# Moving two dense node layers one stage later in a four-layer graph network: relation layer beside the second convolution, update layer beside attention, first convolution alone

### What does this kernel compute?

```python
x = _layernorm(x + gcn(x))          # two graph convolutions, 64 -> 128 -> 64, relu between
x = _layernorm(x + attention(x))    # edge softmax (gelu scores) per destination, plus x @ res_W + res_b
x = _layernorm(x + relations(x))    # edge softmax over 10 relation weights, edge features of width 64
x = _layernorm(x + messages(x))     # edge MLP, sum per destination, then an update MLP 128 -> 128 -> 64
```

### Which lines change?

The first convolution loses its dense layer, and two of its PSUM tiles (`a_hidden_t`, `a_conv_t`) get a second bank. The second convolution carries the dense relation layer in place of the update layer, and `b_rows_t` gets a second bank. Attention carries the dense update layer in a slim form: one bank for its sums and one for its hidden values, the two halves of the hidden layer computed one after the other in that bank. To make room, attention's `t_rows_t` goes from two banks to one, and its softmax shares are kept in SBUF (`own_share`) and no longer in two PSUM banks. The data volumes and the arithmetic stay the same.

```diff
-            self.sum_t = [pb(c, f"{tag}_sum_t{h}", [P, 512]) for h in range(2)]
+            self.deep = 1 if slim else 2
+            self.sum_t = [pb(c, f"{tag}_sum_t{h}", [P, 512]) for h in range(self.deep)]
             if mlp:
-                self.hidden_t = pb(c, "n_hidden_t", [P, 2, 512])
+                self.hidden_t = pb(c, "n_hidden_t", [P, 512] if slim else [P, 2, 512])
                 self.hidden = sb(c, "n_hidden", [P, 2, 2, 512])
             if layer == "relations":
                 self.hidden_t = pb(c, "n_hidden_t", [P, 512])
...
         def sums(self, n):
-            return self.sum_t[n % 2][:, :].rearrange("p (g j d) -> p g j d", g=2, d=D)
+            return self.sum_t[n % self.deep][:, :].rearrange("p (g j d) -> p g j d", g=2, d=D)
...
+        def project_half(self, pe, odd, lag):
+            def at_turn(n):
+                pe.wait_ge(self.copied[n], self.copied.done(n))
+                if odd:
+                    pe.wait_ge(self.bent[n], self.bent.part(n, 1))
+                elif n >= 1:
+                    pe.wait_ge(self.bent[n - 1], self.bent.done(n - 1))
+                k = slice(odd * D, odd * D + D)
+                nc.tensor.matmul(self.hidden_t[:, :], u_w1_2[k, :], self.turned_s[k, n % 4, :], start=True, stop=True).then_inc(self.projected[n], 1)
+            return at_turn, lag, BLOCKS
+
+        def bend_half(self, act, odd, lag):
+            def at_turn(n):
+                act.wait_ge(self.projected[n], self.projected.part(n, odd + 1))
+                if n >= 2:
+                    act.wait_ge(self.summed[n - 2], self.summed.done(n - 2))
+                nc.scalar.activation(self.hidden[:, n % 2, odd, :], self.hidden_t[:, :], ACT.Relu, bias=u_b1[:, 0:1]).then_inc(self.bent[n], 1)
+            return at_turn, lag, BLOCKS
...
             if not self.gcn:
-                if n >= 2:
-                    pe.wait_ge(self.ready[n - 2], self.ready.done(n - 2))
-            to, rows_s = self.sum_t[n % 2], self.turned_s[:, n % 4]
+                if n >= self.deep:
+                    pe.wait_ge(self.ready[n - self.deep], self.ready.done(n - self.deep))
+            to, rows_s = self.sum_t[n % self.deep], self.turned_s[:, n % 4]
             hidden = self.hidden[:, n % 2] if self.layer in ("relations", "update") else None
...
     def first_conv_phase():
         with ExitStack() as c:
-            nodes = Nodes(c, "relations")
...
             rows_t = [pb(c, f"a_rows_t{h}", [P, EDGE_BLOCK]) for h in range(2)]
-            hidden_t = pb(c, "a_hidden_t", [P, EDGE_BLOCK])
-            conv_t = pb(c, "a_conv_t", [P, TILES, D])
+            hidden_t = [pb(c, f"a_hidden_t{h}", [P, EDGE_BLOCK]) for h in range(2)]
+            conv_t = [pb(c, f"a_conv_t{h}", [P, TILES, D]) for h in range(2)]
...
                         for t in range(TILES):
-                            if t == TILES // 2 and n >= 5:
-                                pool.wait_ge(nodes.ready[n - 5], nodes.ready.done(n - 5))
+                            if t == TILES // 2 and n >= 4:
+                                pool.wait_ge(scanned[n - 4], scanned.done(n - 4))
...
-                    over_turns((store_nodes, 7, BLOCKS), (store, 7, BLOCKS), (load, 0, BLOCKS), (load_nodes, 0, BLOCKS), (load_rooted, 3, BLOCKS),
+                    over_turns((store, 7, BLOCKS), (load, 0, BLOCKS), (load_rooted, 3, BLOCKS),
                                (by_groups(load_flags), 0, BLOCKS))
-                    nodes.wait_stored(sp)
...
                         pe.wait_ge(root_in[n // GROUP], root_in.done(n // GROUP))
-                        if n >= 1:
-                            pe.wait_ge(bent[n - 1], bent.done(n - 1))
-                        nc.tensor.matmul(hidden_t[:, :], split9[:, V_B1:V_B1 + HID], root[:, (n // GROUP) % 2, place_of(n)], start=True, stop=False)
+                        if n >= 2:
+                            pe.wait_ge(bent[n - 2], bent.done(n - 2))
+                        nc.tensor.matmul(hidden_t[n % 2][:, :], split9[:, V_B1:V_B1 + HID], root[:, (n // GROUP) % 2, place_of(n)], start=True, stop=False)
                         pe.wait_ge(scanned[n], scanned.done(n))
-                        nc.tensor.matmul(hidden_t[:, :], w1_2[:, :], scan[:, n % 2, :], start=False, stop=True).then_inc(projected[n], 1)
+                        nc.tensor.matmul(hidden_t[n % 2][:, :], w1_2[:, :], scan[:, n % 2, :], start=False, stop=True).then_inc(projected[n], 1)
...
                         pe.wait_ge(bent[n], bent.done(n))
-                        if n >= 1:
-                            pe.wait_ge(conv_made[n - 1], conv_made.done(n - 1))
+                        if n >= 2:
+                            pe.wait_ge(conv_made[n - 2], conv_made.done(n - 2))
                         for t in range(TILES):
-                            last = nc.tensor.matmul(conv_t[:, t, :], hidden[:, n % 2, t * P:(t + 1) * P], w2_cen[:, 0:D], start=True, stop=True)
+                            last = nc.tensor.matmul(conv_t[n % 2][:, t, :], hidden[:, n % 2, t * P:(t + 1) * P], w2_cen[:, 0:D], start=True, stop=True)
...
-                    over_turns((sum_nodes, 2, BLOCKS), (convolve, 3, BLOCKS), (project_nodes, 1, BLOCKS), (turn, 1, BLOCKS),
-                               (turn_nodes, 0, BLOCKS), (project, 2, BLOCKS))
+                    over_turns((convolve, 3, BLOCKS), (turn, 1, BLOCKS), (project, 2, BLOCKS))
...
-                    over_turns((bend, 3, BLOCKS), (squares_nodes, 2, BLOCKS), (roots_nodes, 2, BLOCKS), (bend_nodes, 1, BLOCKS),
-                               (copy_nodes, 0, BLOCKS))
+                        nc.scalar.activation(hidden[:, n % 2, :], hidden_t[n % 2][:, :], ACT.Relu).then_inc(bent[n], 1)
+
+                    over_turns((bend, 2, BLOCKS))
...
-                    over_turns((powers_nodes, 2, BLOCKS), (scale_conv, 3, BLOCKS), (add_terms, 3, BLOCKS), (invert_nodes, 2, BLOCKS),
-                               (scale_nodes, 2, BLOCKS), (sum_up, 1, BLOCKS), (scale, 0, BLOCKS))
+                    over_turns((scale_conv, 3, BLOCKS), (add_terms, 3, BLOCKS), (sum_up, 1, BLOCKS), (scale, 0, BLOCKS))
...
     def second_conv_phase():
         with ExitStack() as c:
-            nodes = Nodes(c, "update")
+            nodes = Nodes(c, "relations")
             norm = SlotNorm(c, eased=True)
...
-            rows_t = pb(c, "b_rows_t", [P, EDGE_BLOCK])
+            rows_t = [pb(c, f"b_rows_t{h}", [P, EDGE_BLOCK]) for h in range(2)]
...
-                        if n >= 1:
-                            pe.wait_ge(scanned[n - 1], scanned.done(n - 1))
+                        if n >= 2:
+                            pe.wait_ge(scanned[n - 2], scanned.done(n - 2))
                         for t in range(TILES):
-                            last = nc.tensor.transpose(rows_t[:, t * P:(t + 1) * P], rows[:, n % 4, t, :], ident[:, :])
+                            last = nc.tensor.transpose(rows_t[n % 2][:, t * P:(t + 1) * P], rows[:, n % 4, t, :], ident[:, :])
                         last.then_inc(turned[n], 1)
...
@@ -1903,7 +1886,8 @@
         X = CHUNK + 11
         RING, SCANS = X + 4, X + 4
         with ExitStack() as c:
-            soft = Softmax(c, CHUNK, False, True)
+            nodes = Nodes(c, "update", slim=True)
+            soft = Softmax(c, CHUNK, False, False)
             norm = SlotNorm(c)
...
-            rows_t = [pb(c, f"t_rows_t{h}", [P, EDGE_BLOCK]) for h in range(2)]
+            rows_t = pb(c, "t_rows_t", [P, EDGE_BLOCK])
...
+                    over_turns((store_nodes, 5, BLOCKS), (load, 0, BLOCKS), (load_nodes, 0, BLOCKS), (load_soft, 0, BLOCKS), soft.after(11, soft.store_betas, sp),
+                               (load_betas, X, BLOCKS), (store, X + 5, BLOCKS))
                     norm.wait_stored(sp)
+                    nodes.wait_stored(sp)
...
-                        if n >= 2:
-                            pe.wait_ge(scanned[n - 2], scanned.done(n - 2))
+                        if n >= 1:
+                            pe.wait_ge(scanned[n - 1], scanned.done(n - 1))
                         for t in range(TILES):
-                            last = nc.tensor.transpose(rows_t[n % 2][:, t * P:(t + 1) * P], rows[:, n % 3, t, :], ident[:, :])
+                            last = nc.tensor.transpose(rows_t[:, t * P:(t + 1) * P], rows[:, n % 3, t, :], ident[:, :])
                         last.then_inc(turned[n], 1)
...
                     def turn_shares(eng, k):
-                        soft.turn_shares(eng, k, weighed, (k - 1) * CHUNK - 1)
-                    over_turns((turn, 1, BLOCKS + X), (add_up, X + 2, BLOCKS), (match, 2, BLOCKS),
+                        soft.turn_shares(eng, k, soft.total_entered, k)
...
+                    over_turns((turn, 1, BLOCKS + X), nodes.project_half(pe, 0, 1), (add_up, X + 2, BLOCKS), (match, 2, BLOCKS),
+                               (sum_nodes, 2, BLOCKS), nodes.project_half(pe, 1, 1), (turn_nodes, 0, BLOCKS),
```

(64 more changed lines are left out.)

10 lines of the change are left out of this document (removed).

### What does the profiler show before the change?

How to read it: one execution, slowest core, us unless ns; L and a number is a source line. 1 busy time by engine, 2 the same in 40 slices (tenths; PEclk the granted TensorE clock), 3 DMA queues, 4 the chain that set the end, 5 groups by cost and what they waited for, 6 DMA issues and landing times. The chain is left out here.

```text
span 6293.1 us, 80161 instructions
## 1 busy us (share of the span) xinstructions
PE 5180.0 (82%) x25341; PEld 3315.2 (53%) x25341; DVE 3326.4 (53%) x6936; ACT 1899.6 (30%) x3531; POOL 2657.3 (42%) x2761
## 2 busy tenths in 40 slices
PE   6899998888889999638888579999999867777776
PEld 1266666666666677405556435555555534444443
DVE  9755555455544444435555358777787622222222
ACT  0055554333333333201111014444444311121121
POOL 0144443555544444445451403233222056666665
PEclk9899998899989999855555588888888677777777
DMA  1177676677654554323342223333333122212221
GB/s 31 43 213 220 209 215 189 162 175 180 173 145 133 135 136 131 93 49 92 80 98 57 53 72 93 88 87 90 85 87 83 28 65 54 53 45 52 53 53 25
DMA packets 1124519, 649.11 MB, mean 103 GB/s; under 512 B 907542, under 2 KB 940589, under 8 KB 1124104
## 3 DMA queue, kind: packets, MB, share of 16 engines
q1 hardware_dynamic: 1036296, 555.84, 32.5%
q0 software_dynamic: 87808, 88.16, 7.0%
HBM read 384.69 MB, written 261.63 MB: 103 GB/s over the span
## 5 line engine op out<-in xcount | busy, mean ns | idle before, releaser
L2146 POOL DMA_INDIRECT r_got<-x_table,slot_idx x392 | 396.2, 1011 | 1073.4 <-DVE r_rows L2340 794.8
L1047 POOL DMA_INDIRECT o_rows<-in_x_dram,dst_idx x392 | 371.0, 946 | 670.6 <-POOLq L347 266.0
L1488 POOL DMA_INDIRECT b_rows<-h_table,slot_idx x392 | 370.7, 946 | 436.4 <-DVE n_res L1021 314.6
L2591 DVE TENSOR_TENSOR_SCAN m_both<-m_keep,m_both,m_rows_t 128x512 f32<-128x512 bf16 x97 | 124.1, 1280 | 811.2 <-remote 460.6
L2464 POOL DMA_INDIRECT out_dram<-s_res,put_out x392 | 390.8, 997 | 355.9 <-DVE s_res L1241 222.3
L1931 POOL DMA_INDIRECT t_got<-x_table,slot_idx x392 | 371.1, 947 | 384.6 <-DVE t_rows L2041 236.3
L1305 POOL DMA_INDIRECT a_got<-node_table,src_idx x392 | 373.3, 952 | 365.5 <-DVE n_res L1021 203.8
L2238 PE MATMUL r_source_t<-r_masked,rel_pair 64*128 64x512 f32 x980 | 525.6, 687 | 0.0
L2240 PE MATMUL r_own_t<-r_masked,rel_pair 64*128 64x512 f32 x980 | 525.4, 687 | 0.0
L1007 DVE TENSOR_REDUCE n_power<-n_square 128x8 f32<-128x512 f32 x294 | 200.9, 683 | 609.6 <-issue 321.0
L2456 POOL DMA_INDIRECT m_rows<-x_table,slot_idx x392 | 377.5, 963 | 340.3 <-POOLq L2136 221.1
(11 more groups left out here) (390 smaller groups left out, 12965.8 us busy)
## 6 DMA issues: line engine op xcount, KB each, us to landing
x_table<-n_res SPq DMA_DIRECT2D x196, 256.0 KB
n_rows<-x_table SPq DMA_DIRECT2D x196, 256.0 KB
x_table<-s_res SPq DMA_DIRECT2D x294, 128.0 KB
node_table<-n_wide SPq DMA_DIRECT2D x98, 272.0 KB
h_table<-n_conv SPq DMA_DIRECT2D x98, 256.0 KB
x_table<-s_res SPq DMA_DIRECT2D x98, 256.0 KB
r_feats<-in_edge_attr_dram SPq DMA_DIRECT2D x390, 64.0 KB
n_rows<-in_x_dram SPq DMA_DIRECT2D x97, 256.0 KB
```

What stands on the lines that cost most here:

```text
L1047: nc.gpsimd.indirect_dma_start(out=rows[:, n % 4, t, :], out_offset=None, in_=x, in_offset=bass.IndirectOffsetOnAxis(ap=dst_idx[:, n * TIL ...
L1488: nc.gpsimd.indirect_dma_start(out=rows[:, n % 4, t, 0:D], out_offset=None, in_=h_table, in_offset=bass.IndirectOffsetOnAxis(ap=slot_idx[: ...
L2146: nc.gpsimd.indirect_dma_start(out=got[:, n % RING, t, :], out_offset=None, in_=x2_table, in_offset=bass.IndirectOffsetOnAxis(ap=slot_idx[ ...
```

### How long did it take before?

| what | value |
|---|---|
| time, median of 3 runs | 6283.97 us (6279.2 to 6299.29) |
| profiled execution, its time | 6295.01 us |
| profiled execution, its span | 6293.1 us |
| mean granted TensorE clock | 0.818 |
| busy: TensorE matmul, VectorE, ScalarE, GpSimd | 82%, 53%, 30%, 42% |
| gathers of the first convolution start | 1088.2 to 1787.2 us |
| gathers of the second convolution start | 1819.3 to 2594.3 us |
| gathers of attention start | 2628.1 to 3350.0 us |

### What happened to the run time?

Slower: a run takes 14.3% more time than it did.

The changed kernel takes 7183.05 us (7168.52 to 7194.45, 8 runs) where the kernel before takes 6286.78 us (6270.26 to 6299.29, 8 runs): ratio 1.1427, 95% interval 1.1408 to 1.1445.

| stage | before, us | after, us | difference |
|---|---|---|---|
| up to the first convolution | 1088.2 | 1093.1 | +5 |
| first convolution | 731.1 | 649.8 | -81 |
| second convolution | 808.8 | 716.6 | -92 |
| attention | 905.6 | 1984.8 | +1079 |
| relations and messages | 2759.4 | 2746.9 | -12 |

A forecast was written before the change was run, and what follows sets the result against it. Limits: GpSimd held back by the dense layer's rows in the first convolution, TensorE in the second and, with waits, in attention. 6284 - 175 - 140 + 430 + 30 = about 6430 us, range 6190 to 6680.

The forecast's parts named there:

- first convolution alone: First convolution without the dense layer: a turn falls from 7.2 us to 5.0 to 5.6, saving 175 us.
- second convolution with the relation layer: Second convolution: the relation layer replaces the update layer, a turn falls from 8.0 to 6.5 us, saving 140 us.
- attention's first 25 turns: Attention's starting turns: some 25 of them hide most of the update layer's work, losing only 30 us.
- attention behind them: Attention's other 73 turns: each grows from about 7.4 to 13.3 us, 73 x 5.9 = 430 us lost.
- the mixed clock: Attention: TensorE's clock stays mixed, as the message stage's 0.78 where TensorE waits, giving a turn of 13.3 us.
- if the clock stayed low: Attention: with TensorE stuck at the low clock, the whole time would pass 6700 us; no separate chance given.
- The update layer's own work: Attention: the update layer adds about 4.6 us of TensorE at full clock, or 9 at half.
- the sum for a full clock: Attention at full clock through wider matmuls: loss only 73 x 3.5 = 255 us, time 6225 us; faster overall had 0.30.
- The wait that the prediction feared: Attention: each turn TensorE waits for squares, powers, weights and scan, about 2.7 us after its last work.

The follow-up runs named there:

- the kernel with the same order of work: Changed kernel with attention's scan ahead of the powers in VectorE's order and the second hidden half directly behind the score matmul in TensorE's: 7147.93 us.

### Why was the prediction right in direction and wrong in size?

The prediction was 6430 us, slower, with 6190 to 6680 as its range; the kernel took 7183.05 us. It was built from stage terms:

| term of the sum | predicted, us | measured, us |
|---|---|---|
| first convolution alone | -175 | -81 |
| second convolution with the relation layer | -140 | -92 |
| attention's first 25 turns | +30 | +265 |
| attention behind them | +430 | +814 |

Of the 753 us by which the sum fell short, 384 lie in attention behind its starting turns, 235 in these turns, and 142 in the two convolutions; the other stages were 8 us shorter.

**The main cause, which was found: the update layer's matmuls are paid in full, at 1.2 GHz, in the stage where TensorE was already the limit.** In the changed kernel TensorE works back to back in attention, 17.8 us a turn with no wait, at a granted clock of 0.51, and attention grew from 906 to 1985 us. TensorE's busy time in it grew by 1076 us and its idle time by 3. The update layer's own part of such a turn is 10.9 us (the two halves of its hidden layer 2 x 2.01, sums 5.84, transposes 1.0), and 98 x 10.9 = 1068 us, close to the measured +1079. With the update layer left out and everything else kept, the kernel took 6067.05 us, and attention 894 us. Beside the second convolution the same matmuls had run at a clock near 1.00, and their narrow sums took 262 ns each where they now take 385.

**The step that failed most was the clock.** The prediction put a turn of attention at 10.9 us at full clock, at 13.3 at the mixed clock that it expected (0.78, as in the message stage), and let the time pass 6700 us if the clock stayed low. The last came true: the clock was 0.51, and the steady part took 1355 us for 73 turns, 18.6 us a turn. By its own terms the low level gives 7.4 us for attention's turn, 9 for the update layer and 2.7 of waiting, 19.1 us. The mixed clock was carried over from a stage with other matmuls. In attention the trace of the kernel before had already shown TensorE 93% busy at 0.52; that reading, a busy engine that stays at the low level, was the one to carry on, since nothing in the change took those matmuls away.

**The update layer's own work was sized too small as well.** The prediction gave it 4.6 us of TensorE a turn at full clock and 9 at half; the traces show about 5.8 and 10.9. In the kernel before, its five groups of matmuls add up to 617 us in the second convolution, 6.3 us a turn, where the prediction had counted the two largest of them, at 4.1. So its turn of 10.9 us at full clock, with 2.7 us of waiting in it, came out close partly by luck: with VectorE's scan put ahead of the update layer's powers, two turns in a row at 2.4 GHz measured 10.2 us each, of which TensorE worked 9.5. (Two slips changed little: the sum for a full clock, 6225 us, leaves out the prediction's own 30 us for the starting turns, and 53 gathers were read where the row counts 54.)

**That the clock is a cause and not a by-product** is shown by two runs. Two more full-array matmuls in each of attention's turns (and two in the first convolution's), so only more work, made the kernel 206 us faster than the same kernel without them (6886.71 against 7092.68 us): attention at 0.79 in place of 0.53, and 1685 us in place of 1927. And feeding the hidden halves through all 128 rows, half of the weights zero, with the same instructions and columns, made it 278 us faster than the kernel with the same order of work (6870.38 against 7147.93 us): attention at 0.71 in place of 0.54, and 1653 us in place of 1950. Neither brought the clock to 1.00 throughout, so what the low clock costs in all was not measured; it is at least the 297 us that attention gained in the second of them. An estimate from two turns without a long wait, 17.5 us at 1.2 GHz and 10.2 at 2.4, both with the scan ahead of the powers, is 98 x 7.3 = 715 us.

**The wait that the prediction feared was real but small.** It gave TensorE a 2.7 us wait per turn, for squares, powers, weights and scan. At 1.2 GHz TensorE had so much work behind the update layer's sums that little of it showed: idle time was 72 us of 1355, and 8 of these were spent on the scan. Putting the scan ahead of the powers made attention 58 us shorter (the kernel took 7092.68 us). With the second half of the hidden layer ahead of the sums, which leaves less work behind them, TensorE waited 116 us for the scan and the kernel took 170 us more (7353.23 us). The banks that attention's own tiles gave up cost nothing: without the update layer, attention was 12 us shorter than in the kernel before. The update layer's single banks were not tried with two; in the steady part they can have cost at most those 72 us of idle time, and at 2.4 GHz a turn with all of them took 10.2 us.

**The starting turns hid nothing.** The prediction took the 211 us from attention's first gather to its first weighted rows as room for the update layer, since TensorE had been mostly idle in it, and charged 30 us. After the change this stretch took 476 us. TensorE's idle time in it was 148 us before and 145 after, so there was as much of it as before, and the update layer's work came on top: TensorE was busy for 268 us more, which is 10.7 us for each of 25 turns, at the low clock. Between 2500 and 2600 us of the span TensorE was busy for 14 us while the burst of gathers ran, and one wait lasted 73 us. Idle time of a few turns can be filled only if what is put there can run then; here it could not. What held it was not isolated.

**The convolutions gave about half.** In the first, the relation layer was named as what held the gathers, at 147.5 us of waits in 500; with it gone, a turn was 6.3 us (616 us for 98 blocks), not 5.0 to 5.6, since GpSimd now waited for the stage's own scan, 130.7 us. The clock there fell from 0.91 to 0.52. With added matmuls at 0.87 the stage took 654 us where it took 636, but these matmuls used up what the clock gave, so the clock's part is open. Another reading, a ring of four blocks too short for the way from gather to scan, was only taken from the waits and not tried. In the second, a turn was 7.0 us and not 6.5; GpSimd still waited 226.0 us for the dense layer's rows, and this was not tried either.

### What carries over to other kernels?

Before work is moved into another stage, read its price there: the engine that ends last in that stage, and the clock at which this engine runs, not the durations from where the work stands now. A stage in which TensorE is busy and yet at the low level charges more for every matmul moved into it (here 385 ns for 262). A wait that is removed shows the next one, so count what a stage can win from the second-longest wait, not from the longest.

### What did the runs show of the hardware?

TensorE can work nearly without a pause and stay at 1.2 GHz: in attention of the changed kernel 1282.86 us busy of 1355, at 0.51. The Trainium skill, on the page "TensorE: Matmul & The Clock Gate", in Part 1 on the clock gate, says that activity releases the throttle on TensorE's clock. The trace agrees only for some matmuls: there the clock rose behind the score matmul and the source scores that follow it at the end of each of the seven chunks of 14 blocks, and nowhere else from 2600 to 4300 us. With the scan ahead of the powers the same pair did not raise it at one chunk's end (3698.69 us), so even that is not a rule.

A matmul of 64 rows and one of 128 rows with zeros in half of the weights take the same time at the same clock (2.07 and 2.08 us for a pair of instructions), and yet the stage around them ran at 0.54 with the one and at 0.71 with the other. The same sequence of matmuls can run at either level: with the scan ahead of the powers, two turns of 10.2 us ran at 2.4 GHz once the clock had risen, until a wait of 4.56 us, and turns of 17.5 us at 1.2 GHz elsewhere. A long wait is not the only thing behind which it fell: with all 128 rows it fell at 3342.4 us, where the last waits had been 1.4 and 0.3 us.

In the first convolution the clock went from 0.91 to 0.52 when the dense layer left it, and the stage still became shorter, by 81 us: a stage can gain although its clock falls. Here GpSimd's gathers waited for VectorE's results in both kernels (203.8 us before, 130.7 after).
